# A relation-typed graph layer: two relations stacked over the height of the TensorE array, with the edge features turned twice

### What does this kernel compute?

```python
proj = jnp.einsum('ni,rio->nro', nfeat, relation_weight)
t_r = proj[src, etype]
h_r = proj[dst, etype]
att = jnp.sum(t_r * jnp.tanh(h_r + efeat), axis=-1)
...   # softmax of att over the edges of one destination: a
h_nb = segment_sum(nfeat[src] * a[:, None], dst)
out = leaky_relu((nfeat + h_nb) @ res_fc_w.T) + leaky_relu(nfeat * h_nb @ res_fc2_w.T)
x = layernorm(x + out)
```

### What does the change do?

The source features of a step are written twice side by side (`xx[:, 0]`), so that a transpose puts the same 64 features in both halves of the partitions; then the same is done with the destination features (`xx[:, 1]`). ScalarE writes these copies, one of 128 x 1024 per side. A mask compares the two halves with two different relations (`rel_k`), and a matmul of 128 rows by 64 columns multiplies with the stacked weights of both. The ten masks of a step stay ten: five for the sources, five for the destinations. `xT_ps` is filled twice per step, the second time ahead of `quad(s, 4)`. Even and odd columns of a step, no longer its first and second half, take the two halves of the partitions of `t_ps` and `h_ps`.

```diff
-        w_rel = sb("w_rel", [P, R, D])
+        w_pair = sb("w_pair", [P, KP, D])
+        rel_k = sb("rel_k", [P, KP])
+        xx = sb("xx", [P, 2, COLS, 2, D])
...
-            def turn_in(s):
-                pe.wait_ge(gathered[s % RX], sum(len(columns(n)) for n in range(s % RX, s + 1, RX)) * DMA)
-                if s in ROW_BLOCKS:
-                    pe.wait_ge(rows_in[ROW_BLOCKS.index(s)], P * DMA)
-                wait(pe, masked, s * R)
+            def turn_in(s, side):
+                pe.wait_ge(twice_done, 2 * s + side + 1)
+                wait(pe, masked, s * R + side * KP)
+                half = cols(s) // 2
                 for j in range(cols(s)):
-                    mm = pe.transpose(xT_ps[:, j * P:(j + 1) * P], xsd[:, s % RX, j, :, :].rearrange("p a f -> p (a f)"),
+                    k = j % 2 * half + j // 2
+                    mm = pe.transpose(xT_ps[:, k * P:(k + 1) * P], xx[:, side, j, :, :].rearrange("p a f -> p (a f)"),
                                       ident[:, :])
...
                 for i in range(half):
-                    for h in range(2):
-                        mm = pe.matmul(h_ps[h * D:(h + 1) * D, i * P:(i + 1) * P], ea[:, s % RE, h * half + i, :], ident[:, :],
-                                       start=(i == 0), stop=False, skip_group_check=True)
+                    mm = pe.matmul(h_ps[:, i * P:(i + 1) * P], ea[:, s % RE, 2 * i:2 * i + 2, :].rearrange("p h f -> p (h f)"),
+                                   ident[:, :], start=(i == 0), stop=False, skip_group_check=True)
...
             def quad(s, r):
+                side, k = divmod(r, KP)
                 pe.wait_ge(masked, s * R + r + 1)
...
                 for h in range(2):
-                    pe.matmul(t_ps[h * D:(h + 1) * D, 0:n], w_rel[0:D, r, :], xm[0:D, b, h * n:(h + 1) * n],
-                              start=(r == 0), stop=(r == R - 1), skip_group_check=True)
-                    mm = pe.matmul(h_ps[(1 - h) * D:(2 - h) * D, 0:n], w_rel[D:P, r, :], xm[D:P, b, (1 - h) * n:(2 - h) * n],
-                                   start=False, stop=(r == R - 1), skip_group_check=True)
+                    mm = pe.matmul((t_ps, h_ps)[side][h * D:(h + 1) * D, 0:n], w_pair[:, k, :], xm[:, b, h * n:(h + 1) * n],
+                                   start=(side == 0 and k == 0), stop=(k == KP - 1), skip_group_check=True)
...
+                if main:
+                    turn_in(s, 1)
                 if main:
                     quad(s, 4)
...
                 if 0 <= s + 1 < NS:
-                    turn_in(s + 1)
+                    turn_in(s + 1, 0)
...
+            def twice(s, side):
+                if side == 0:
+                    act.wait_ge(gathered[s % RX], sum(len(columns(n)) for n in range(s % RX, s + 1, RX)) * DMA)
+                    if s in ROW_BLOCKS:
+                        act.wait_ge(rows_in[ROW_BLOCKS.index(s)], P * DMA)
+                wait(act, xT_done, 2 * s - 1 + side)
+                n = cols(s)
+                act.copy(xx[:, side, 0:n, :, :], xsd[:, s % RX, 0:n, side, :].unsqueeze(2).to_broadcast([P, n, 2, D])
+                         ).then_inc(twice_done, 1)
...
                         heads(f, g)
+                if main_next:
+                    twice(s + 1, 0)
                 if D0 is not None:
                     dense_relu(D0)
...
                     pair_out(f, 2)
+                if main_next:
+                    twice(s + 1, 1)
                 if D2 is not None:
                     dense_copy(D2)
...
             def mask(s, r):
                 n = cols(s) * P
+                if r % KP == 0:
+                    v.wait_ge(xT_done, 2 * s + r // KP + 1)
                 if r == 0:
-                    v.wait_ge(xT_done, s + 1)
                     v.wait_ge(typ_in[s % RT], turn(s, RT) * DMA)
                 wait(v, quad_done, s * R + r + 1 - RM)
-                v.scalar_tensor_tensor(xm[:, (s * R + r) % RM, 0:n], typ[:, s % RT, 0:n], float(r), xT_ps[:, 0:n],
+                v.scalar_tensor_tensor(xm[:, (s * R + r) % RM, 0:n], typ[:, s % RT, 0:n], rel_k[:, r % KP:r % KP + 1], xT_ps[:, 0:n],
                                        ALU.is_equal, ALU.mult).then_inc(masked, 1)
...
                     mask(s, 4)
-                if main:
-                    mask(s, 5)
                 if DP is not None:
                     dense_sum(DP)
                 if D0 is not None:
@@
                     sum_one(e, 0)
                     sum_one(e, 1)
+                if main:
+                    mask(s, 5)
                 if main:
                     mask(s, 6)
```

More of the change, by code:

```diff
@@ L44, in gnn_resnorm @@
     R = relw.shape[0]
+    KP = R // 2
     T = -(-E // P)
@@ L53, in gnn_resnorm @@
     A0 = (P - 1) // DMA * DMA
-    assert D == 64 and T % QUAD == 0 and (N - (ND - 1) * DB) % DR == 0 and 0 < LASTC < T and T - LASTC <= E
+    assert R % 2 == 0 and D == 64 and T % QUAD == 0 and (N - (ND - 1) * DB) % DR == 0 and 0 < LASTC < T and T - LASTC <= E
     def cols(s):
@@ L190, in gnn_resnorm @@
         rows_in, ids_in = sems("rows_in", len(ROW_BLOCKS)), sem("ids_in")
-        at_done = sem("at_done")
+        at_done, twice_done = sem("at_done"), sem("twice_done")
         typ_in = sems("typ_in", RT)
@@ L259, in _ @@
             for h in range(2):
-                sp.dma_start(w_rel[h * D:(h + 1) * D, :, :], relw.rearrange("r i o -> i r o")).then_inc(w_in, DMA)
+                sp.dma_start(w_pair[h * D:(h + 1) * D, :, :], relw.rearrange("(k h) i o -> h i k o", h=2)[h]).then_inc(w_in, DMA)
             heads = dst[T:(P - 1) * T].rearrange("(p c) -> p c", c=T)
@@ L433, in _ @@
             pe.transpose(s_ps[:, D:2 * D], res_rows[:, D:3 * D], ident[0:D, 0:D]).then_inc(resT, 1)
-            pe.wait_ge(setup_t, 1)
+            pe.wait_ge(setup_t, 2 if T % COLS else 1)
             pe.transpose(y_ps[:, 0:P], type_f[:, 0:P], ident[:, :])
@@ L459, in scores @@
                 for i in range(half):
-                    mm = pe.matmul(s_ps[:, b:b + 2 * half].rearrange("p (h i) -> p i h", h=2)[:, i, :],
-                                   prod[:, i * P:(i + 1) * P], ones2[:, :], start=True, stop=True)
+                    mm = pe.matmul(s_ps[:, b + 2 * i:b + 2 * i + 2], prod[:, i * P:(i + 1) * P], ones2[:, :],
+                                   start=True, stop=True)
                 mm.then_inc(att_done, 1)
@@ L688, in _ @@
                 DP = 3 * s + 2 if 3 * s + 2 in tiles(s - 1) else None
+                main_next = 1 <= s + 1 < NS
                 quarters, done = 2 * groups(f) if 0 <= f < NS else 0, tiles(s - 1)
@@ L753, in _ @@
                     dense_relu(D2)
+                if s == -1:
+                    twice(0, 0)
+                    twice(0, 1)
                 if s == NS + 3:
@@ L773, in _ @@
             v.memset(eps_t[:, :], EPS)
+            for k in range(KP):
+                for h in range(2):
+                    v.memset(rel_k[h * D:(h + 1) * D, k:k + 1], float(2 * k + h))
             v.memset(es[:, RS - 1, COLS - 1, :], 0.0)
@@ L782, in _ @@
             v.wait_ge(type_in, 4 * DMA)
-            v.tensor_copy(type_f[:, :], type_i[:, :]).then_inc(setup_t, 1)
+            for c0, s_n, half in [(0, T // COLS, COLS // 2), (T // COLS * COLS, 1, T % COLS // 2)]:
+                if half:
+                    c1 = c0 + s_n * 2 * half
+                    v.tensor_copy(type_f[:, c0:c1].rearrange("p (s h i) -> p s i h", h=2, i=half),
+                                  type_i[:, c0:c1].rearrange("p (s i h) -> p s i h", h=2, i=half)).then_inc(setup_t, 1)
             v.wait_ge(resT, 1)
```

### Where does the old version spend its time?

One profiled execution on the slowest core, in us unless ns is written; L12 is line 12 of the kernel. 1 busy time (PEld: TensorE's weight loads), 2 busy tenths in 40 slices (PEclk: granted clock), 3 DMA queues, 4 the chain that ended last, 5 costly groups with the idle time before them and its releaser, 6 DMA issues.

```text
span 1077.5 us, 15049 instructions
## 1 busy us (share of the span) xinstructions
PE 663.9 (62%) x3976; PEld 360.3 (33%) x3976; DVE 645.0 (60%) x1114; ACT 497.0 (46%) x1474; POOL 576.1 (53%) x590
## 2 busy tenths in 40 slices
PE   0278567668658567568658677583475576678420
PEld 0144234335335334234335244242133222333310
DVE  1175467577577577586577585672464576568540
ACT  0134445546447447457547456372134343446670
POOL 7534644643644654655644555516666666551276
PEclk9887888887878787788878787876677779688655
DMA  5123233232232332332332331222011101110000
GB/s 129 37 65 102 54 95 90 60 91 83 72 97 66 90 98 65 88 99 66 91 95 68 87 85 48 69 67 60 16 55 55 54 20 51 49 31 14 22 17 17
DMA packets 49459, 70.45 MB, mean 65 GB/s; under 512 B 17450, under 2 KB 20966, under 8 KB 49374
## 3 DMA queue, kind: packets, MB, share of 16 engines
q1 hardware_dynamic: 30750, 52.33, 15.2%
q0 software_dynamic: 18624, 17.16, 7.4%
HBM read 45.61 MB, written 25.78 MB: 66 GB/s over the span
## 4 chain that ended last, share of the span: by engine, by line
PE 35%; issue 24%; another core or an unknown queue 17%; ACT 12%; DVE 6%; POOL 4%; DMA 0%; ACTq 0%; DVEq 0%; POOLq 0%
PE t_ps L481 14%; PE y_ps L498 8%; PE s_ps L516 5%; POOL out L404 4%; ACT o_t L629 3%; PE s_ps L460 2%; PE tr_ps L506 2%; DVE xm L847 2%; PE h_ps L470 2%; ACT wx L642 2%; ACT out_r L681 1%; PE tr_ps L491 1%; ACT sqd L622 1%; PE xT_ps L448 1%
## 5 line engine op out<-in xcount | busy, mean ns | idle before, releaser
L380 POOL DMA_INDIRECT xsd<-in_x,ends_i x384 | 374.5, 975 | 331.2 <-PE h_ps L483 178.4
L481 PE MATMUL t_ps<-xm,w_rel 64*64 64x512 f32 (+1 forms) x1000 | 299.6, 703 | 17.4 <-DVE xm L847 11.9
L847 DVE SCALAR_TENSOR_TENSOR xm<-typ,xT_ps 128x1024 f32<-128x1024 f32 (+1 forms) x250 | 292.3, 1186 | 18.9 <-remote 12.7
L483 PE MATMUL h_ps<-xm,w_rel 64*64 64x512 f32 (+1 forms) x1000 | 300.1, 703 | 0.0
L404 POOL DMA_INDIRECT out<-out_r,row_i x196 | 198.5, 1013 | 125.1 <-issue 52.5
L498 PE MATMUL y_ps<-bd_cat,dT 128*128 128x256 f32 x392 | 133.6, 501 | 24.8 <-issue 13.5
L656 ACT COPY uwT<-tr_ps 128x512 f32<-128x512 f32 x49 | 28.7, 586 | 224.0 <-remote 186.3
L516 PE MATMUL s_ps<-bd_both,uwT 128*128 128x128 f32 x392 | 87.1, 357 | 64.7 <-issue 63.9
L516 PEld LDWEIGHTS s_ps<-bd_both,uwT 128*128 128x128 f32 x392 | 66.2, 240 | 161.8 <-issue 151.8
L498 PEld LDWEIGHTS y_ps<-bd_cat,dT 128*128 128x128 f32 x392 | 96.1, 257 | 46.2 <-issue 15.4
L481 PEld LDWEIGHTS t_ps<-xm,w_rel 64*64 64x64 f32 x1000 | 64.1, 151 | 119.7 <-issue 80.9
(11 more groups left out here) (143 smaller groups left out, 833.2 us busy)
## 6 DMA issues: line engine op xcount, KB each, us to landing
xsd<-in_x SPq DMA_DIRECT2D x1024, 0.2 KB
x_in<-in_x SPq DMA_DIRECT2D x48, 256.0 KB
typ<-typ_d SPq DMA_DIRECT2D x24, 512.0 KB
out<-o_t SPq DMA_DIRECT2D x48, 256.0 KB
xsd<-in_x,ends_i POOLq DMA_INDIRECT x384
hist<-es SPq DMA_DIRECT2D x24, 256.0 KB
ea<-in_edge_attr SPq DMA_DIRECT2D x24, 224.0 KB
out<-out_r,row_i POOLq DMA_INDIRECT x196
```

Of the source, the lines that this page charges most:

```text
L380: pool.indirect_dma_start(xsd[:, s % RX, j, side, :], None, x[:, :], bass.IndirectOffsetOnAxis(ap=ends_i[:, side, c:c + 1], axis=0),).then ...
L481: pe.matmul(t_ps[h * D:(h + 1) * D, 0:n], w_rel[0:D, r, :], xm[0:D, b, h * n:(h + 1) * n], start=(r == 0), stop=(r == R - 1), skip_group_c ...
L483: mm = pe.matmul(h_ps[(1 - h) * D:(2 - h) * D, 0:n], w_rel[D:P, r, :], xm[D:P, b, (1 - h) * n:(2 - h) * n], start=False, stop=(r == R - 1) ...
L847: v.scalar_tensor_tensor(xm[:, (s * R + r) % RM, 0:n], typ[:, s % RT, 0:n], float(r), xT_ps[:, 0:n], ALU.is_equal, ALU.mult).then_inc(mask ...
```

### How long did it take before?

| | before |
|---|---|
| time, median of 3 runs | 1073.64 us (1064.68 to 1078.76) |
| profiled execution: its own time, its span | 1079.25 us, 1077.5 us |
| mean granted TensorE clock | 0.780 of full speed |
| TensorE matmul busy | 663.9 us, 62%, 3976 instructions |
| TensorE weight load busy | 360.3 us, 33%, 3976 instructions |
| VectorE busy | 645.0 us, 60% |
| ScalarE busy | 497.0 us, 46% |
| GpSimd busy | 576.1 us, 53% |

### What was predicted before the run?

The prediction took a step of about 37 us to be bound by latency, with ScalarE's waits, and matmul savings next to nothing. Adding 20 us of copies and turn to 1074 us gave 1094 us, range 1045 to 1135 us.

### What happened to the run time?

New time over old: 1.0099, so slower.

The changed kernel took 1086.31 us (median of 26 runs, 1074.58 to 1096.26), the kernel before 1074.33 us (26 runs, 1064.68 to 1089.42): ratio 1.0099, 95% interval 1.007 to 1.0129. It is 1% slower. A ratio is given as it was recorded with its interval, and differs by up to 0.4% from the quotient of the two medians beside it. The profiled execution took 1092.32 us, above the median, and spans 1090.6 us against 1077.5 us.

The account below looks back on a forecast made before the run.

Parts of the forecast that it names:

- the old matmuls already fill the array: TensorE's relation matmuls: two passes per relation, some 0.9 us, before and after, so halving the instructions saves next to nothing.
- The sizes of what is added: Per step: eight more TensorE transposes at 136 ns, 1.1 us, and two ScalarE copies of 1024 elements, some 2.3 us.
- the first copy (of the source features) hides in ScalarE's wait for the dense product: On ScalarE, the first new copy stands just ahead of the dense wait (74.4 us) and should mostly hide in it.
- 0.8 us per step of copies and turn lie on the path: Of 3.4 us added per step on ScalarE and TensorE, 0.8 us lengthens the latency-bound step, 20 us in all.
- The other side: ScalarE's unnamed waits (186.3 us) are instruction loading; about 2000 fewer TensorE records save a fifth: about 1056 us; over 2% faster: 0.22.

### Why the prediction's total was right and its terms were not

The main cause: the second copy and the second turn together add 3.3% to the time, the stacked matmuls save 2.6%, and the other edits add 0.3%, which leaves the changed kernel 1% slower. With the stacked matmuls but neither ScalarE's copy of the destination features (the second copy) nor the second filling of `xT_ps` in mid-step (the second turn), the kernel took 0.977 of the time before; with that copy put back 0.992, with the turn put back 0.998, with both, which is the change, 1.010. The kernels that leave out a copy or a turn mix the features or leave some out of the sums, so they measure time and are no kernels to use. The ratios come from several chips, each to the kernel before on the same chip; the first two rows and a repeat of the change (1088.49 us, 1.0111) are from one. The first five rows have all the other edits of the change.

| what was run | us | ratio to before (95%) |
|---|---|---|
| four matmuls per relation, neither second copy nor second turn | 1077.49 | 1.0031 (1.0004 to 1.0059) |
| stacked matmuls, neither | 1052.32 | 0.9773 (0.9718 to 0.9828) |
| stacked, second copy | 1066.51 | 0.9922 (0.9876 to 0.9969) |
| stacked, second turn | 1070.08 | 0.9980 (0.9946 to 1.0013) |
| stacked, both: the change | 1086.31 | 1.0099 (1.007 to 1.0129) |
| kernel before plus a copy at the second copy's place | 1084.08 | 1.0093 (1.0051 to 1.0134) |
| kernel before plus the second turn | 1080.65 | 1.0179 (1.0115 to 1.0243) |

The forecast was 1094 us, in 1045 to 1135 us; the measured 1086.31 us lies 8 us below it. The likeliest class was put at over 2% slower (0.46), and it came out within 2% (0.32). That the number is so near is luck: two errors cancel.

- *That the old matmuls already fill the array, so that halving their number saves TensorE next to nothing.* Right of TensorE's time: four relations took 3.82 us after the change, two passes each, and in the runs without second copy and second turn the matmuls were busy for 113.9 us stacked and 110.7 us unstacked in the same 400 us. The Trainium skill, "TensorEngine Tiling (Array Packing)", section Tiling Modes, states that 128 by 64 makes two tiles, which work in parallel. The trace agrees, by the 3.82 us. Wrong as a statement on the kernel: stacking took it from 1077.49 us to 1052.32 us where neither second copy nor second turn was there. This is the first step that failed. It looked at how long matmuls run, not at what the other engines wait for.
- *The sizes of what is added.* Right: 133 ns per transpose (136 forecast) and 1049 ns per copy (some 1170 forecast).
- *That the first copy (of the source features) hides in ScalarE's wait for the dense product.* Consistent with the runs: with the first copy, the slower masks, the wider edge matmuls and the sixth mask's later place, but old matmuls, the kernel took 1.003 of the time before. All four together cost 0.3%. No run took the first copy, or the slower masks (1243 ns against 1186 ns), alone.
- *That 0.8 us per step of copies and turn lie on the path, 20 us in all.* The step that failed in size. From the second copy to the next tanh ScalarE doesn't stand still in 12 of the 13 steps that also carry dense tiles, so most of the copy's 1.05 us lengthens the step: by 0.76 us (41.10 to 41.86 us) where the copy was put into the old kernel by itself, which made it 0.9% slower. The second turn was priced at its 1.1 us of transposes, and its wait at nothing. But the sixth mask needs TensorE's signal of that turn: in the changed kernel VectorE stood still for 77.2 us ahead of masks (18.9 us before), 3.3 us in each of those steps ahead of the sixth, and with the turn left out for 2.4 us. Leaving it out took the ratio from 1.010 to 0.992. Put into the old kernel, the turn cost 1.8% on a chip where that kernel was fast (1058.11 to 1080.65 us), with 186.4 us of such waits; on the other chips this was not run. Second copy and second turn together cost 1.0099 - 0.9773 = 3.3%, about 35 us, where 20 us were forecast for them and the first copy.
- *The other side: that the unnamed waits are waits for instructions, and fewer records shorten them, 1056 us.* Its number is near what the kernel without second copy and second turn showed (1052 us), and fewer records are part of what stacking changes; its reason finds no support. A long wait of ScalarE ended 0.02 us after the trace's record of a TensorE signal that came 12.83 us behind the modelled end of its matmul, and no packet of TensorE's instructions moved during that wait. Of ScalarE's waits of over 5 us that the profile puts down to no instruction, 21 before and 22 after, such a packet fell into two and three. TensorE's instruction packets fell from 32 to 24, of 0.39 MB / 24 = 16 KB each. The Trainium skill, "Runtime: NRT & Kernel Launch", section Instruction fetch mechanics, calls the cost of such refills mostly hidden. The two and three waits agree with that.

What stays open: why stacking saves. TensorE's late signals, like the one of 12.83 us, are still there with it. Where neither second copy nor second turn was there, ScalarE's idle time in 400 us fell by 45.2 us ahead of its copy of the transposed pair rows (`uwT`), and grew by 28.3 us ahead of its copy of the products that TensorE makes of them later (`l`); in all it fell by 12 us. Whether the number of matmuls or their shape does it, no run tells. Nor was the clock held fixed: over the first 6 us behind ScalarE's tanh of a step the granted clock was 1.00 of full speed in 5 of 13 steps stacked and in one of 13 unstacked. Alone in the old kernel stacking showed no steady gain (1072.85 us, four runs from 1051.70 to 1076.93 us), and undone in the changed kernel it cost 0.6% by ratios from different chips, within their intervals. So the 2.6% is shown only where second copy and second turn are left out, and the terms add only roughly.

### What carries over to other kernels?

Read a step's end from the chain of waits and not from the busy shares: ScalarE was busy for half of the span, and yet a copy of 1.05 us per step, in the stretch where ScalarE alone sets the pace, cost most of its length. A helper is priced by the waits that it puts between engines as well as by its own time: the second turn was 1.1 us of transposes per step, and the masks waited 3.3 us for its signal. A change that adds helper work to save matmuls is judged by where the helpers stand in each engine's order; here the kernel without second copy and second turn was 2.3% faster than the one before, and with them it was 1% slower. When a forecast comes out right, take the change apart all the same: this one was the difference of two terms of about 25 and 35 us, both misjudged.

### What did the runs show of the hardware that was not expected?

TensorE's signals can be late by many microseconds. In the trace before, 180 of 518 recorded semaphore updates of TensorE came over 1 us after the modelled end of the matmul that sends them, in the trace after 152 of 510; of 1019 and 1073 updates on semaphores that VectorE or ScalarE alone sends it was two and three. In the steps with dense tiles the latest came in groups, 0.06 to 0.09 us apart, mostly 1 to 3 us after the last of a run of 9 to 16 gathers that GpSimd issued with 0.3 us between them. In the trace without the second turn the run of gathers had 16 members in most of these steps, and the updates were then 13.0 us late. That the gathers hold the signals up is a reading of these times; it was not tried with the gathers paced otherwise. Since the matmul's end is modelled, the trace can't tell a late signal from a matmul that ends late.

A mask with its relation from a table (one value per partition) took 1243 or 1244 ns on average in all seven traces that have the table, and 1186 or 1187 ns in all four with a constant.

The kernel before took 1058 us on one chip and 1073 to 1074 us on the others, so only ratios to runs on the same chip are compared here.
